# A vision tower on one core: third turn made from twofold tokens, residual copied by ScalarE, last stage's turns in pairs

## The edit

- Norm 2 writes each token twice side by side (`xn_two`), and four transposes make both copies at once; before, products with the identity wrote the two halves one by one. The shift by one token (8 columns) moves from the turn into the copy: ScalarE copies the upper 64 partitions of both banks, VectorE the lower 64, shifted, and GpSimd clears the first 8 columns at the start.
- The residual `h2b` is copied by ScalarE without the bias, in place of VectorE's addition; the bias becomes a 65th row of the product that adds the sum over the tokens (`w_total`, `total_rep`).
- The last stage's list of products by group and turns back is put in another order.
- In norm 0 the copies of the turned tokens come ahead of VectorE's residual and of ScalarE's table load for Exp.
- The second product of the position MLP goes to the other 64 columns of TensorE, and one more filler product precedes it.

```diff
-WARM = dict(wait=6, patches=3, norm_0=6, turned_0=2, att_turned=1, norm_1=8,
+WARM = dict(wait=6, patches=4, norm_0=6, turned_0=2, att_turned=1, norm_1=8,
...
-        w_total = sb("w_total", [D, D])
-        total_rep = chosen[0:D, 0, 0:2, :].rearrange("p j e -> p (j e)").rearrange("p (l b) -> p l b", b=B)
+        w_total = sb("w_total", [D + 1, D])
+        total_rep = chosen[0:D + 1, 0, 0:2, :].rearrange("p j e -> p (j e)").rearrange("p (l b) -> p l b", b=B)
...
+            fill(xp[D:P, 0:B], 0.0)
...
+            kept(nc.gpsimd.tensor_copy(w_total[D:D + 1, :], bias_row[D:D + 1, :]))
+            nc.gpsimd.tensor_tensor(w_total[0:D, :], mw_t[0:D, PAIRS:PAIRS + 1].to_broadcast([D, D]), w2c[0:D],
...
-                elif g >= in_attention:
+                elif g == in_attention:
+                    pool.wait_ge(c_kept, 1)
+                    pool.wait_ge(routed, g)
+                    nc.gpsimd.memset(total_rep[D:D + 1, :, :], 1.0).then_inc(row_ready, 1)
+                    pool.wait_ge(row_ready, 1)
+                if g >= in_attention:
...
             root(0, 1.0 + EPS, 1)
-            load_table(ACT.Exp, 1)
-
             act.wait_ge(x1_turned, 1)
             A(mn_t[:, 0, :], bank[X1_BANKS[0]][:, 0:P], ACT.Identity, bias=beta, scale=gamma).then_inc(mn_a, 1)
+            load_table(ACT.Exp, 1)
...
             root(2, 1.0, 0)
-            act.wait_ge(x3_turned, 1)
-            A(xp[:, HALVES[0]], bank[X3_BANKS[0]][:, HALVES[0]], ACT.Copy).then_inc(xp_first, 1)
-            act.wait_ge(xp_first, 1)
-            act.wait_ge(xp_second, 1)
+            act.wait_ge(centred_ready, 3)
+            A(by_two(h2b), pairs(SUM_BANKS), ACT.Copy).then_inc(h2_kept, 1)
+            for s in range(2):
+                act.wait_ge(x3_turned, s + 1)
+                A(xp[0:D, HALVES[s]], bank[X3_BANKS[s]][0:D, HALVES[0]], ACT.Copy).then_inc(xp_top, 1)
+            act.wait_ge(xp_top, 2)
+            act.wait_ge(xp_low, 2)
...
-                    if n == 1:
+                    if n in (1, 2):
...
-            keep(0, pairs(TOK_BANKS), bo_row, h0b)
             dve.wait_ge(x1_turned, 2)
             V.tensor_scalar(mn_t[:, 1, :], bank[X1_BANKS[1]][:, 0:P], gamma, beta, ALU.mult, ALU.add).then_inc(mn_dve, 1)
+            keep(pairs(TOK_BANKS), bo_row, h0b)
...
-            keep(2, pairs(SUM_BANKS), bias_row, h2b)
-
-            dve.wait_ge(x3_turned, 2)
-            V.tensor_copy(xp[:, HALVES[1]], bank[X3_BANKS[1]][:, HALVES[0]]).then_inc(xp_second, 1)
+
+            for s in range(2):
+                dve.wait_ge(x3_turned, s + 1)
+                V.tensor_copy(xp[D:P, B + s * 2 * P:B + (s + 1) * 2 * P], bank[X3_BANKS[s]][D:P, HALVES[0]]).then_inc(xp_low, 1)
...
+            def turn_twice(n, banks_of, made):
+
+                for j in range(J):
+                    if j % 2 == 0:
+                        pe.wait_ge(x_norm, 2 * n + j // 2 + 1)
+                    last = nc.tensor.transpose(bank[banks_of[j // 2]][:, j % 2 * P:(j % 2 + 1) * P], xn_two[:, j, :, :].rearrange("p r d -> p (r d)"), ident)
+                    if j % 2 == 1:
+                        last.then_inc(made, 1)
...
-                mm(bank[EMB_BANKS[c]][0:D, HALVES[0]], pos_w2, pos_hid[:, cols], start=True, stop=False)
+                mm(bank[EMB_BANKS[c]][c * D:(c + 1) * D, HALVES[0]], pos_w2, pos_hid[:, cols], start=True, stop=False)
...
-                                  start=(k == 0 and r == 1), stop=(k == KB - 2))
+                                  start=(k == 0 and r != c), stop=(k == KB - 2))
...
-            for s in range(2):
-                pe.wait_ge(x_norm, 2 * 2 + s + 1)
-                top, low = bank[X3_BANKS[s]][0:D, :], bank[X3_BANKS[s]][D:P, :]
-                mm(top[:, 0:P], xn[:, 2 * s, :], ident, start=True, stop=True)
-                mm(low[:, B:B + P], xn[:, 2 * s, :], ident, start=True, stop=True)
-                if s == 0:
-                    mm(low[:, 0:B], zeros[:, 0:D], zeros[:, 0:B], start=True, stop=True)
-                    mm(bank[X3_BANKS[1]][D:P, 0:B], xn[:, 1, :], ident[:, P - B:P], start=True, stop=True)
-                mm(top[:, P:2 * P], xn[:, 2 * s + 1, :], ident, start=True, stop=True)
-                mm(low[:, B + P:2 * P], xn[:, 2 * s + 1, :], ident[:, 0:P - B], start=True, stop=True).then_inc(x3_turned, 1)
-            pe.wait_ge(h_kept, 2)
+            turn_twice(2, X3_BANKS, x3_turned)
+            pe.wait_ge(row_ready, 1)
+            pe.wait_ge(h2_kept, 1)
             open_with(T4_BANKS, h2b)
...
-                mm(bank[T4_BANKS[s]][:, 0:2 * D], total_rep[:, :, :].rearrange("p l b -> p (l b)"), w_total[:, :].unsqueeze(1).to_broadcast([D, 2, D]),
+                mm(bank[T4_BANKS[s]][:, 0:2 * D], total_rep[:, :, :].rearrange("p l b -> p (l b)"), w_total[:, :].unsqueeze(1).to_broadcast([D + 1, 2, D]),
...
-            for n in range(NL * J):
+            by_group(0)
+            by_group(1)
+            for n in range(2, NL * J, 2):
                 by_group(n)
-                if n >= 1:
-                    turn_back(n - 1)
+                turn_back(n - 2)
+                turn_back(n - 1)
+                by_group(n + 1)
+            turn_back(NL * J - 2)
             project_out(0)
             project_out(1)
             turn_back(NL * J - 1)
```

More of the change, by code:

```diff
@@ L243, in build_tower @@
         var_ready = sem("var_ready")
+        centred_ready = sem("centred_ready")
+        h2_kept = sem("h2_kept")
+        row_ready = sem("row_ready")
         std_ready = sem("std_ready")
@@ L290, in build_tower @@
         x3_turned = sem("x3_turned")
-        xp_first = sem("xp_first")
-        xp_second = sem("xp_second")
+        xp_top = sem("xp_top")
+        xp_low = sem("xp_low")
         total_ready = sem("total_ready")
@@ L423, in _ @@
             kept(nc.gpsimd.tensor_copy(wc[0:D, 0, :], w1c))
-            nc.gpsimd.tensor_tensor(w_total[:, :], mw_t[0:D, PAIRS:PAIRS + 1].to_broadcast([D, D]), w2c[0:D],
+            kept(nc.gpsimd.tensor_copy(w_total[D:D + 1, :], bias_row[D:D + 1, :]))
+            nc.gpsimd.tensor_tensor(w_total[0:D, :], mw_t[0:D, PAIRS:PAIRS + 1].to_broadcast([D, D]), w2c[0:D],
                                     ALU.mult).then_inc(wc_ready, 1)
@@ L524, in _ @@
             act.wait_ge(total_ready, B)
-            A(total_rep[:, :, :], total[:, :].unsqueeze(1).to_broadcast([D, TJ, B]), ACT.Copy).then_inc(total_kept, 1)
+            A(total_rep[0:D, :, :], total[:, :].unsqueeze(1).to_broadcast([D, TJ, B]), ACT.Copy).then_inc(total_kept, 1)
             def keep_bias(l):
@@ L570, in kept, with keep @@
                 settle()
-            def keep(n, src, bias, dst):
+            def keep(src, bias, dst):
                 V.tensor_tensor(by_two(dst), src, bias.unsqueeze(1).unsqueeze(1).to_broadcast([P, 2, 2, D]), ALU.add).then_inc(h_kept, 1)
@@ L585, in layer_norm @@
                 dve.wait_ge(var_ready, J * (n + 1))
-                kept(V.tensor_tensor(by_two(centred), src, by_two(mean_var)[:, :, :, 0:1].to_broadcast([P, 2, 2, D]), ALU.subtract))
+                V.tensor_tensor(by_two(centred), src, by_two(mean_var)[:, :, :, 0:1].to_broadcast([P, 2, 2, D]), ALU.subtract).then_inc(centred_ready, 1)
+                dve.wait_ge(centred_ready, n + 1)
                 dve.wait_ge(std_ready, n + 1)
@@ L668, in _ @@
             kept(V.tensor_copy(route_f[:, :, :], route.rearrange("p (b y) -> p y b", b=B)))
-            dve.wait_ge(zeroed, 6)
+            dve.wait_ge(zeroed, 7)
             V.tensor_scalar(mask_t[0:NE, :].rearrange("p (y b x) -> p y b x", b=B, x=NP),
@@ L703, in _ @@
             layer_norm(2, pairs(SUM_BANKS), t3_made, (1, 2))
-            keep(2, pairs(SUM_BANKS), bias_row, h2b)
-            dve.wait_ge(x3_turned, 2)
-            V.tensor_copy(xp[:, HALVES[1]], bank[X3_BANKS[1]][:, HALVES[0]]).then_inc(xp_second, 1)
+            for s in range(2):
+                dve.wait_ge(x3_turned, s + 1)
+                V.tensor_copy(xp[D:P, B + s * 2 * P:B + (s + 1) * 2 * P], bank[X3_BANKS[s]][D:P, HALVES[0]]).then_inc(xp_low, 1)
             dve.wait_ge(wc_ready, 1)
-            dve.wait_ge(xp_first, 1)
-            dve.wait_ge(xp_second, 1)
+            dve.wait_ge(xp_low, 2)
+            dve.wait_ge(xp_top, 2)
             for i in range(PE_PAIRS, PAIRS):
@@ L724, in _ @@
             layer_norm(3, pairs(T4_BANKS), t4_made, (1, 2))
-            keep(3, pairs(T4_BANKS), bo2_row, h3b)
+            keep(pairs(T4_BANKS), bo2_row, h3b)
             dve.wait_ge(x4_turned, 2)
@@ L804, in _ @@
                     last.then_inc(tok_made, 1)
-            pe.wait_ge(zeroed, 5)
+            pe.wait_ge(zeroed, 7)
             keep_warm(WARM["norm_0"])
@@ L889, in _ @@
             keep_warm(WARM["norm_1"], 1)
[L890 to L895, removed]
+            turn_twice(1, X2_BANKS, x2_turned)
             pe.wait_ge(dma_w1[0], 32)
@@ L984, in _ @@
             keep_warm(WARM["norm_2"])
-            for s in range(2):
-                pe.wait_ge(x_norm, 2 * 2 + s + 1)
```

(18 more changed lines are left out.)

## The program it belongs to

```python
h = tok(x)                                # patches @ Wp + bp + position MLP
h = h + attn(layernorm(h), ...)           # 8 heads, softmax over tokens of a block
h = h + moe(layernorm(h), ...)            # 64 experts of width 128, top 2
h = h + conv(layernorm(h), ...)           # see below
h = h + ffn(layernorm(h), ...)            # 16 experts by route, 2 layers, width 128

# conv: input_data is the normalised h, shape (8, 64, 64); m = 40
total = sum(input_data, axis=1)
for l in 1..m:
    shifted = input_data moved by l tokens, zeros ahead
    h_hatt += memory_weights[l] * shifted
    win += shifted
h_hatt += memory_weights[0] * (total - win)
return input_data @ W1 + h_hatt @ W2 + bias
```

## Baseline

| | before |
|---|---|
| median of 3 runs (lowest to highest) | 127.98 us (127.64 to 130.53) |
| the profiled execution, its time | 128.16 us |
| the profiled execution, its span | 126.0 us |
| TensorE matmul (PE) busy | 117.5 us, 93% |
| VectorE (DVE) busy | 80.0 us, 63% |
| ScalarE (ACT) busy | 61.4 us, 49% |
| GpSimd (POOL) busy | 50.6 us, 40% |
| granted TensorE clock, all 40 slices | 9 (90% or more) |
| chain that ended last: PE, DVE, DMA, ACT | 74%, 15%, 4%, 3% |

### One profiled run, no edit

The page is one execution under the profiler, slowest core; times in us unless marked ns, Lnnn a source line. Parts: engine busy times, 40 slices in busy tenths (PEclk is TensorE's granted clock), DMA queues, the critical chain, the costliest instruction groups (busy, mean ns, idle before and its releaser), DMA issues.

```text
span 126.0 us, 2986 instructions
## 1 busy us (share of the span) xinstructions
PE 117.5 (93%) x999; PEld 59.7 (47%) x999; DVE 80.0 (63%) x192; ACT 61.4 (49%) x127; POOL 50.6 (40%) x97
## 2 busy tenths in 40 slices
PE   5798799999999999999999999999998899879992
PEld 2264699894452323333233323232326653667771
DVE  0007344546558469999997898688788876642232
ACT  4103623931795766477355725755483075322240
POOL 7707626998557656578777701100110000000000
PEclk9999999999999999999999999999999999999999
DMA  4999999999500125766656665544300000000001
GB/s 113 344 381 440 440 259 226 244 276 328 235 3 0 42 95 198 197 221 202 207 182 207 201 204 183 163 142 165 120 0 0 0 0 5 0 0 5 0 5 42
DMA packets 8546, 19.14 MB, mean 152 GB/s; under 512 B 2512, under 2 KB 2960, under 8 KB 8147
## 3 DMA queue, kind: packets, MB, share of 16 engines
q1 hardware_dynamic: 8368, 18.90, 46.8%
q10 hardware_dynamic: 163, 0.06, 0.2%
HBM read 18.69 MB, written 0.26 MB: 150 GB/s over the span
## 4 chain that ended last, share of the span: by engine, by line
PE 74%; DVE 15%; DMA 4%; ACT 3%; issue 2%; ACTq 0%; DVEq 0%
PE banks L916 22%; PE banks L930 21%; PE banks L1057 6%; PE banks L819 6%; DMA wide<-in_early 4%; DVE wide L722 3%; PE banks L970 2%; PE banks L790 2%; PE banks L864 2%; PE banks L881 2%; PE banks L1037 1%; DVE stats L581 1%; DVE mean_var L584 1%; DVE wide L685 1%; DVE centred L586 1%
## 5 line engine op out<-in xcount | busy, mean ns | idle before, releaser
L510 ACT ACTIVATE hb<-banks,late 128x512 f32<-128x512 f32 x60 | 36.8, 687 | 22.7 <-PE banks L916 22.1
L916 PE MATMUL banks<-x_two,w_two 64*128 64x512 f32 x128 | 32.1, 616 | 0.3
L930 PE MATMUL banks<-hb,w2e 128*64 128x512 f32 x128 | 30.3, 603 | 0.0
L685 DVE SCALAR_TENSOR_TENSOR wide<-banks,b_t,room 128x512 f32<-128x512 f32 x31 | 23.1, 746 | 4.3 <-PE banks L930 4.2
L691 DVE TENSOR_TENSOR half<-half,wide 128x512 f32<-128x512 f32 x29 | 20.4, 705 | 1.0
L916 PEld LDWEIGHTS banks<-x_two,w_two 64*128 64x128 f32 x128 | 11.0, 185 | 19.5 <-issue 11.9
L930 PEld LDWEIGHTS banks<-hb,w2e 128*64 128x64 f32 x128 | 7.9, 136 | 20.8 <-ACT hb L510 10.8
L443 POOL COPY w_two<-w_experts 128x256 f32 x16 | 7.5, 474 | 21.4 <-PE banks L916 19.3
L443 POOL COPY w_own<-w_experts 128x256 f32 x27 | 11.7, 434 | 7.6 <-issue 6.4
L431 POOL TENSOR_TENSOR w_experts<-w_experts,ws_t 128x256 f32<-128x256 f32 x16 | 11.0, 734 | 3.4 <-DMA w_experts<-in_wr_t 3.4
L762 PE MATMUL banks<-zeros 128*128 128x512 bf16 x32 | 9.7, 427 | 1.3 <-POOL zeros L405 1.3
(11 more groups left out here) (186 smaller groups left out, 158.2 us busy)
## 6 DMA issues: line engine op xcount, KB each, us to landing
room<-gates_dram SPq DMA_DIRECT2D x64, 128.0 KB, 3.1
w_experts<-in_wr_t SPq DMA_DIRECT2D x1, 2048.0 KB, 15.3
w_two<-in_w SPq DMA_DIRECT2D x8, 256.0 KB, 10.5
w2e<-in_w2e SPq DMA_DIRECT2D x1, 2048.0 KB, 15.7
wide<-in_patches SPq DMA_DIRECT2D x3, 512.0 KB, 5.8
w_qkvg<-in_qkvg SPq DMA_DIRECT2D x1, 1024.0 KB, 8.9
late<-in_late SPq DMA_DIRECT2D x1, 620.5 KB, 9.8
wo_rows<-in_wo_diag SPq DMA_DIRECT2D x4, 64.0 KB, 14.2
```

Of the source, the lines that this page charges most:

```text
L510: A(hb[:, s % HELD, :], bank[Z_BANKS[s % QUAD]][:, :], ACT.Relu, bias=b1_t[:, expert_of(s):expert_of(s) + 1]).then_inc(h_relu, 1)
L685: V.scalar_tensor_tensor(prod[:, i % 2, :], bank[Y_BANKS[i % QUAD]][:, :], b2_t[:, i:i + 1], gates_sb[:, u, :], ALU.add, ALU.mult).then_in ...
L916: last = mm(bank[Z_BANKS[(2 * i + r) % QUAD]][:, :], w1_two[rows, i, :], x2_two[rows, :], start=True, stop=True)
L930: last = mm(bank[Y_BANKS[i % QUAD]][k * D:(k + 1) * D, :], w2e[:, k * E // 2 + i, :], hb[:, (2 * i + k) % HELD, :], start=True, stop=True)
```

## Measured

Run time went down by 1.3%.

| | before | after |
|---|---|---|
| median of 22 runs (lowest to highest) | 128.28 us (127.48 to 132.71) | 126.48 us (125.89 to 131.06) |
| ratio, after to before | | 0.9867, 95% interval 0.9842 to 0.9892 |
| the profiled execution, its time | 128.16 us | 126.19 us |
| the profiled execution, its span | 126.0 us | 124.4 us |

The ratio stands for 1.7 us gained (128.28 x 0.0133), and its interval for 1.4 to 2.0 us.

The account below looks back on a forecast made before the run. Where the change acts, a chain of short steps between engines (VectorE's normalisation, TensorE's turns, copies, TensorE's products) was taken to set the time. Savings of 0.15 + 0.35 + 0.3 = 0.8 us gave 127.2 us, range 126.4 to 128.0.

Parts of the forecast that it names:

- The last stage: Last stage, where TensorE has no gaps: three pairs of turns, about 0.15 us per further turn, save about 0.3 us.
- Norm 2: Norm 2: scaling gets longer, turns much shorter; VectorE's and TensorE's taps begin about 0.35 us earlier, and nothing takes that back.
- Norm 0: Norm 0: with the table load behind ScalarE's copy, VectorE's copy becomes the last release; about 0.15 us go.
- The position product: Position product at the start: saves nothing, since the last patches arrive later.
- The fall of the clock behind norm 2: After norm 2: sparser turns drop the clock to 1.2 GHz, doubling taps' products of 3.9 us; about 131 us; slower: 0.03.

## Afterwards

### Why the prediction had the right way and half the size

The forecast was 127.2 us, 0.8 us less than 127.98, from three terms; measured were 126.48 us and a gain of 1.7 us (1.4 to 2.0). The way and the places were right, and one term was too small. That 126.48 us still lies in the stated range of 126.4 to 128.0 is luck: the forecast stood on 127.98 us, a median of three runs, and 22 runs of the kernel before gave 128.28. From 127.98 a gain of 1.7 us would have ended at 126.3, below the range.

The main cause of the outcome is the order of the last stage. With that order alone the kernel was 1.1 us (0.6 to 1.6) faster, and TensorE did eight products by group and seven turns in 8.98 us (8.97 with the whole change) where it had needed 9.83: 0.86 us less with the whole change.

- The last stage: forecast 0.3 us, measured 0.86. This is the step that was mis-sized. It counted three turns, each 0.11 us cheaper as second of a pair. The second turn of a pair is in fact 0.15 us cheaper, which makes 0.45. (The price came from four turns in norm 1, (0.77 - 0.26) / 3 = 0.17 us for each further one, taken as 0.15; why a turn behind a turn costs less in the last stage, 0.11, no run shows.) Left out was the other side: turning by two also puts the products one behind another, and a product behind a product takes 0.87 us, one behind a turn 1.01, which makes the other 0.42. The kernel before showed a sign of it in its chain (two products in a row 1.95 us, one behind a turn 1.01), but 1.95 / 2 looks like 0.97, because the first product of the stage took 1.08 (1.95 - 0.87) and hid how cheap the second was.
- What the 0.14 us is: with the old order kept, and each turn made by four products of 32 columns, the form of the products by group, every product behind a turn took 0.87 us and the stage 8.72. So it is paid where TensorE passes from full-array turns to 32-column products. That run changed the form and the kind of instruction together. But the 64 dense experts, where only products alternate between two forms, lose 0.15 and 0.20 us at each change as well, so such a loss needs no transpose.
- Norm 2: forecast 0.35 us, measured 0.36 from the scaling to the first tap. Sizing it from norm 1, which already had the twofold form, made it exact: 1.25 us from the scaling to the last turn, in norm 1 before as in norm 2 after. With norm 2's part alone the stretch was the same 1.82 us instead of 2.18, and nothing behind it took the gain back.
- Norm 0: forecast 0.15 us, measured 0.11. The release passed from ScalarE's copy to VectorE's, as said.
- The position product: forecast nothing. With the new start alone (norm 0's copies first, the position product on the other columns, one more filler) the ratio was 1.0004 (0.9973 to 1.0036). The embedding's last products began when the patches landed, anywhere from 8.45 to 9.41 us in five executions.
- The fall of the clock behind norm 2, the way to a slower kernel at 131 us, did not come: in the profiled execution the granted clock is at 90% or more in each of the 40 slices. In the one trace here with a fall, that of the new order alone, the clock was 0.75 in the mean from 15 to 20 us and 1.00 again from 24 us on, far ahead of norm 2.

The terms seen in the traces make 0.86 + 0.36 + 0.11 = 1.33 us, and 0.08 more lie behind the bias row (last section): 1.41 us, at the low end of what was timed. The parts timed alone sum to 1.16% (0.86, 0.34 and -0.04%) of 1.33%. Within the intervals nothing need be left over, but they do not exclude a few tenths of a microsecond without a name.

### What to carry to other kernels

Where TensorE alternates without a gap between full-array turns and products in narrow column tiles, count the passages and price both sides of each: the lone turn and the product after it. Group them as far as the dependences allow, or make the turn in the form of the products; either took about a tenth off the stage here. The dense experts of this kernel still change form 23 times in the chain of the kernel before, 12 times at 0.15 us and 11 times at 0.20, which makes about 4 us (an estimate from that chain; another order there was not tried). To price an instruction behind another of its own form, take the difference between a run of two and a run of one that start alike, not half of the run of two.

### What the runs showed of the hardware that was not expected

VectorE's scaling of a norm took longer where a GpSimd instruction had begun shortly before it. All scalings of norms 1 and 2 in the kernel after (count, then shortest/median/longest in ns, first and last start):

```profile
L605 DVE TENSOR_TENSOR wide<-centred,rstd x4: 420/426/618, 30.6 to 99.8; 128x256 f32<-128x256 f32 x4
```

The same in the kernel with norm 2's part alone:

```profile
L606 DVE TENSOR_TENSOR wide<-centred,rstd x4: 413/421/672, 31.7 to 101.2; 128x256 f32<-128x256 f32 x4
```

The longest are 618 and 672 ns for medians of 426 and 421, both in norm 1: in the kernel after beside a GpSimd copy that began at 30.82, in the other beside a GpSimd addition that began at 31.37. The strongest case is norm 0 in the kernel with the new order of the last stage alone:

```profile
14.49 1.26 POOL L420 TENSOR_TENSOR wc<-mw_rel,late 128x640 f32<-128x640 f32 x1
14.62 1.48 DVE L595 TENSOR_TENSOR xn<-centred,rstd 128x128 f32<-128x128 f32 x2
```

The first of these two scalings took 1275 ns, for a median of 288 at this line; it ended 0.15 us behind GpSimd's addition (15.89 and 15.75). In norm 1 of the same trace VectorE began first, at 35.92, and GpSimd's copy at 35.94: the scaling kept its 418 ns, and the copy took 666 for the 400 of its neighbours. So in these traces the one that began second waited for the first.

In the kernel before the pair in norm 1 took 0.76 us, and GpSimd's copies began at 31.99, behind it. The kernel after thus lost 0.20 us of its gain in this execution because the routed experts' weights had landed earlier, and GpSimd with them (its additions to them began at 18.86 us, for 20.03 before). The Trainium skill, in SBUF — State Buffer, SBUF: two separate sides, has a VectorE operation with two operands in SBUF and a GpSimd operation that reads SBUF exclude each other from one pair of ports; the three long scalings and the long copy agree with that, though no run was made to test it.

The product that adds the sum over tokens has 65 rows with the bias and 64 without. The products behind it, which add up the two halves of the convolution's sums (the fold), take 0.97 us in the chain in both kernels with 65 rows, and 1.05 us in all four with 64. By the reading of the last stage, 65 rows put that product into the full-array form that the fold has; this is only argued, not tried.
